# First feed-forward block prepared inside the last attention turn, with masks, layer-norm statistics and the output bias moved as well

**Profiler page.** How to read it: one execution, slowest core, us unless ns; L and a number is a source line. 1 busy time by engine, 2 the same in 40 slices (tenths; PEclk the granted TensorE clock), 3 DMA queues, 4 the chain that set the end, 5 groups by cost and what they waited for, 6 DMA issues and landing times.

```text
span 275.9 us, 4789 instructions
## 1 busy us (share of the span) xinstructions
PE 243.7 (88%) x1712; PEld 151.2 (55%) x1712; DVE 186.1 (67%) x435; ACT 160.6 (58%) x267; POOL 52.5 (19%) x98
## 2 busy tenths in 40 slices
PE   5979989659976599969999999997779999999993
PEld 2667866434322256443554455353367687878882
DVE  0776898788997789998987787799731312424044
ACT  1256544589026993977885886766631775552520
POOL 4265989700000012300500200200200020000000
PEclk9999999957999999999999999999999999999998
DMA  7993990000000000000000000000000000100204
GB/s 219 350 358 72 266 299 34 0 2 0 2 0 0 0 1 2 0 2 1 2 0 0 2 1 2 0 2 0 0 2 0 1 0 2 64 13 2 76 0 152
DMA packets 11827, 13.33 MB, mean 48 GB/s; under 512 B 2741, under 2 KB 10805, under 8 KB 11573
## 3 DMA queue, kind: packets, MB, share of 16 engines
q1 hardware_dynamic: 11804, 13.05, 15.4%
HBM read 10.95 MB, written 2.10 MB: 47 GB/s over the span
## 4 chain that ended last, share of the span: by engine, by line
PE 39%; ACT 5%; DVE 4%; issue 4%; DVEq 0%; ACTq 0%
PE ps L920 15%; PE ps L930 5%; PE ps L752 4%; PE ps L782 3%; PE ps L818 3%; PE ps L730 2%; PE ps L794 2%; ACT big L1130 2%; ACT stage L339 1%; PE ps L349 1%; PE ps L765 1%; DVE big L1607 1%; PE ps L742 1%; PE ps L802 1%; PE ps L810 1%
## 5 line engine op out<-in xcount | busy, mean ns | idle before, releaser
L1594 DVE SCALAR_TENSOR_TENSOR big<-big,mask 128x1024 f32<-128x1024 f32 x40 | 48.6, 1241 | 5.1 <-ACT big L1130 5.0
L1130 ACT ACTIVATE big<-ps,shift_c 128x1024 f32<-128x1024 f32 x40 | 43.5, 1114 | 11.4 <-PE ps L752 10.0
L1216 ACT ACTIVATE big<-ps,b1e 128x512 fp8e4<-128x512 f32 x32 | 21.8, 686 | 28.2 <-PE ps L920 28.2
L920 PE MATMUL ps<-big_r,w1eh 128*128 128x512 f32 x128 | 35.6, 400 | 1.5 <-DVE big_r L1701 1.5
L329 POOL TENSOR_TENSOR nmean<-mv,minus 128x4 f32<-128x4 f32 x12 | 2.4, 200 | 154.4 <-DVE mv L321 154.4
L920 PEld LDWEIGHTS ps<-big_r,w1eh 128*128 128x128 f32 x128 | 23.4, 188 | 6.1 <-issue 1.7
L1701 DVE TENSOR_TENSOR big_r<-ps,big_r 128x256 fp32r<-128x256 f32 (+1 forms) x16 | 6.1, 420 | 22.2 <-ACT big_r L1210 22.2
L1529 DVE TENSOR_SCALAR_CACHE_REDUCE big<-ps,b1i 128x1024 f32<-128x1024 f32 (+1 forms) x17 | 19.7, 1221 | 1.7 <-PE ps L658 1.7
L1711 DVE TENSOR_TENSOR big<-ps,big 128x256 f16<-128x256 f32 x16 | 6.8, 424 | 20.8 <-PE ps L930 20.0
L658 PE MATMUL ps<-r 128*128 128x512 bf16 x64 | 18.3, 432 | 2.0 <-ACT r L1064 1.1
L920 PE MATMUL ps<-big_r,w1el 128*128 128x512 f32 x64 | 19.7, 390 | 0.0
(11 more groups left out here) (184 smaller groups left out, 439.1 us busy)
## 6 DMA issues: line engine op xcount, KB each, us to landing
x_sb<-x SPq DMA_DIRECT2D x4, 512.0 KB, 6.6
big<-w SPq DMA_DIRECT2D x2, 1024.0 KB, 9.8
out<-r SPq DMA_DIRECT2D x4, 512.0 KB, 2.9
big<-maskT SPq DMA_DIRECT2D x1, 1024.0 KB
big<-w_1T SPq DMA_DIRECT2D x1, 1024.0 KB, 13.7
w1e_sb<-w_1T SPq DMA_DIRECT2D x1, 1024.0 KB, 13.5
big<-maskT SPq DMA_DIRECT2D x4, 208.0 KB
wq_sb<-wq1T SPq DMA_DIRECT2D x1, 512.0 KB
```

Of the source, the lines that this page charges most:

```text
L920: last = mm(bank(2 + m % 4, TB), w[:, k, m * P:(m + 1) * P], xn3T[:, r, k, bass.ds(TB * blk, TB)], start=(n == 0), stop=(n == len(terms) - 1))
L1130: nc.scalar.activation(es[:, u], ps[:, 2 * (u % 2):2 * (u % 2) + 2, :], ACT.Exp, scale=HD ** -0.5, bias=shift_c[:]).then_inc(t_exp, 1)
L1216: nc.scalar.activation(h8[:, blk % 2, m, :], ps[:, 2 + m % 4, :], ACT.Relu, bias=b1e[:, m:m + 1], saturate=False).then_inc(f_h8, 1)
L1594: nc.vector.scalar_tensor_tensor(out=es[:, u], in0=es[:, u], scalar=CAP, in1=mask[:, 1 if u < 2 else 0, TB * blk:TB * (blk + 1)].unsqueeze ...
```

**Starting point.**

| what | value |
| --- | --- |
| time, median of 3 runs (lowest, highest) | 280.64 us (277.5, 280.65) |
| profiled execution, time / span | 277.65 / 275.9 us |
| TensorE (PE) busy | 243.7 us, 88% |
| VectorE (DVE) busy | 186.1 us, 67% |
| ScalarE (ACT) busy | 160.6 us, 58% |
| GpSimd (POOL) busy | 52.5 us, 19% |
| attention turns 1, 2 | 133 to 156, 156 to 178.9 us |
| last turn, then its tail with block 0 | 178.9 to 197.3, 197.3 to 219.1 us |
| mean granted TensorE clock, 50 to 60 and 60 to 66 us | 0.77 and 0.53 |

**Task.**

```python
def reference(x, ctx, mask, ...):
    # L0 attention: one head, no scaling
    Q, K, V = ln(x) @ Wq0.T, ctx @ Wk0.T, ctx @ Wv0.T
    x = x + softmax(Q @ K.T) @ V
    # L0 ffn: inputs quantised to uint8 by ONE max over the whole tensor, weights to int8 by row
    h = relu(quant_linear(ln(x), w1_0, b1_0))          # 256 -> 1024
    x = x + quant_linear(h, w2_0, b2_0)                # 1024 -> 256
    # L1 attention: 16 heads of 16, masked, biases bq, bk, bv, bo
    q, k, v = heads(ln(x) @ wq.T + bq), heads(ctx @ wk.T + bk), heads(ctx @ wv.T + bv)
    s = where(mask == 0, -inf, clip(q @ k.T / 4, -100, 100))
    x = x + merge(softmax(s) @ v) @ wo.T + bo
    # L1 ffn: hidden and w2 rounded to fp8 (4, 3), result rounded to 16-bit float
    h = fp8(relu(ln(x) @ w1.T + b1))
    return x + f16(h @ fp8(w2).T + f16(b2))
```

**Patch.** Block 0 of the last feed-forward is normalised, transposed and multiplied from within the last attention turn: its two turns, high and low parts and tiles 0 and 1 take the places that queries have in the other turns (in the buffers `xnTh`, `xnTl`), and tiles 2 to 7 stand between the pieces of the last block's output. The low part of the weights is made in turns 1 and 2. `out_bias` is gone: the bias, spread to all partitions once, is added to `x_sb` by GpSimd. One `bn_stats` reads two tiles interleaved, its even and odd halves being the two tiles, so no aggregation follows. The mask is loaded ahead of the layer 1 weights and turned into bytes in the first attention. Half of the scaling of the probabilities goes from GpSimd to VectorE, the adds of the first attention come two pairs later, one of the first two transposed inputs is copied by VectorE, the bias of the quantised layer is scaled by factors that are ready earlier, and three of seven opening matmuls are dropped. The diff is cut to its core.

```diff
-        def norm_tile_stats(dve, ln, src, t, j):
-            dve.wait_ge(ln.mv, done(ln.mv, t - j))
-            held(dve)
-            nc.vector.bn_stats(st[:, j, :], src[:, bass.ds(t, 1), :]).then_inc(ln.stats, 1)
...
-        def norm_block_stats(dve, ln, blk):
...
-            for j in range(TPB):
-                nc.vector.bn_aggr(mv[:, j, :], st[:, j, :]).then_inc(ln.mv, 1)
-            dve.wait_ge(ln.mv, done(ln.mv, TPB * blk + TPB))
-            nc.vector.tensor_scalar(ve[:, tiles(blk, 0, TPB)], mv[:, :, 1], LN_EPS, None, ALU.add).then_inc(ln.var, 1)
...
+            nc.vector.bn_stats(st[:, 2 * ln.n + blk % 2, i, :], src[:, t:t + 2, :].rearrange("p t d -> p d t")
+                               ).then_inc(ln.stats, 1)
+        def norm_block_var(dve, ln, blk):
+            dve.wait_ge(ln.stats, TPB // 2 * (blk + 1))
+            nc.vector.tensor_scalar(ve[:, tiles(blk, 0, TPB)], tile_stats(ln, blk)[:, :, 2], 1.0 / D, LN_EPS, ALU.mult,
+                                    ALU.add).then_inc(ln.var, 1)
...
+            sp.dma_start(mraw[:, 0, :], maskT[0:KA, :]).then_inc(d_mask, 16)
+            sp.wait_ge(raw_zero, 1)
+            for j in range(HG):
+                sp.dma_start(mraw[QD * j:QD * j + KR, 1, :], maskT[KA:NK, :]).then_inc(d_mrest, 16)
...
-            sp.dma_start(mraw[:, 0, :], maskT[0:KA, :]).then_inc(d_mask, 16)
-            sp.wait_ge(raw_zero, 1)
-            for j in range(HG):
-                sp.dma_start(mraw[QD * j:QD * j + KR, 1, :], maskT[KA:NK, :]).then_inc(d_mask, 16)
...
-            for _ in range(7):
+            for _ in range(4):
...
+                pe.wait_ge(a_scaled, p + 1)
+                pe.wait_ge(a_scaledv, p + 1)
...
-            pe.wait_ge(d_q0, 32)
-            turn0(0)
             pe.wait_ge(p_ke, 1)
             last.then_inc(p_g, 1)
+            pe.wait_ge(d_q0, 32)
+            turn0(0)
...
-                    mm(ps[0:1, 7, D:2 * D], bv1c[:, c:c + 1], wo1_sb[:, c, :], start=(c == 0), stop=False)
-                mm(ps[0:1, 7, D:2 * D], ones_sb[0:1, 0:1], bo1row[0:1, :], start=False, stop=True).then_inc(v_bias, 1)
+                    mm(ps[:, 7, D:2 * D], bv1c[:, c:c + 1].broadcast_to((P, P)), wo1_sb[:, c, :], start=(c == 0), stop=False)
+                mm(ps[:, 7, D:2 * D], ones_sb[0:1, :], bo1row[0:1, :], start=False, stop=True).then_inc(v_bias, 1)
...
-            bias_projection()
             pe.wait_ge(kz_act, 2)
             spread_max(1, 2)
+            bias_projection()
             for b in range(B):
...
+                        if m == 0 and pair == 0:
+                            pe.wait_ge(b_xqTv if h else b_xqT, 1)
+                        elif m == 0:
+                            pe.wait_ge(b_xqT, 2 + h)
...
-            def out_bias(i, blk):
-                pe.wait_ge(q_bo, 4)
-                pe.wait_ge(t_attn, done(t_attn, 2 * blk + i + 1))
-                mm(ps[:, 5 + 2 * i, :], ones_sb[0:2 * QD, :].bitcast(F32R),
-                   bo2[:].unsqueeze(1).broadcast_to((2 * QD, 2, D)), start=True, stop=False, skip_group_check=True)
             def out_part(i, k, blk):
                 pe.wait_ge(t_aTe, 2 * blk + k + 1)
+                if k == 0:
+                    pe.wait_ge(t_attn, done(t_attn, 2 * blk + i + 1))
                 for jj in range(2):
                     last = mm(ps[:, 5 + 2 * i, D * jj:D * (jj + 1)], attnT[:, k, j * P:(j + 1) * P], wo1_sb[:, k, :],
-                              start=False, stop=(k == DC - 1), skip_group_check=True)
+                              start=(k == 0 and jj == 0), stop=(k == DC - 1), skip_group_check=True)
...
+            def first_turn3(i):
+                pe.wait_ge(t_aTe, 2 * (NBLK - 2) + i + 1)
+                for jj in range(2):
+                    j = 2 * i + jj
+                    pe.wait_ge(LN[3].xn, j + 1)
+                    for c in range(DC):
+                        at = P * (2 * c + jj)
+                        last = nc.tensor.transpose(ps[:, turn_bank(i, NBLK), at:at + P],
+                                                   stage[:, j, c * P:(c + 1) * P], idf[:])
+                    last.then_inc(LN[3].T, 1)
+            def hidden(m, blk):
+                pe.wait_ge(f_h8, done(f_h8, FC * blk + m + 1 - 4))
+                if blk == 0:
+                    if m == 0:
+                        pe.wait_ge(e_lo, DC)
+                        pe.wait_ge(LN[3].xnTl, done(LN[3].xnTl, TPB))
+                    if m == 1:
+                        pe.wait_ge(t_x3, done(t_x3, 2 * (NBLK - 1)))
...
+                    high, low = xnTh, xnTl
+                else:
+                    if m == 0:
+                        pe.wait_ge(LN[3].xnTl, done(LN[3].xnTl, TPB * blk + TPB))
...
+                    high, low = (xn3T[:, r, :, TB * blk:TB * (blk + 1)] for r in range(2))
+                terms = [(w, r, k) for w, r in ((w1eh, high), (w1eh, low), (w1el, high)) for k in range(DC)]
+                for n, (w, r, k) in enumerate(terms):
+                    last = mm(bank(relu_bank(m, blk), TB), w[:, k, m * P:(m + 1) * P], r[:, k, :],
+                              start=(n == 0), stop=(n == len(terms) - 1))
+                last.then_inc(f_mm, 1)
...
-                out_bias(0, blk - 1)
                 out_part(0, 0, blk - 1)
                 attn_turn(1, blk - 1)
-                if not last:
+                if last:
+                    first_turn3(0)
+                else:
                     turn(0, blk + 1)
-                out_bias(1, blk - 1)
                 out_part(1, 0, blk - 1)
                 scores(2, b, blk)
-                if not last:
+                if last:
+                    first_turn3(1)
+                else:
                     turn(1, blk + 1)
                 out_part(1, 1, blk - 1)
-                if not last:
+                if last:
+                    hidden(0, 0)
+                else:
                     queries(0, blk + 1)
                 scores(3, b, blk)
-                if not last:
+                if last:
+                    hidden(1, 0)
+                else:
                     queries(1, blk + 1)
...
             def turn3(j, blk):
-                norm_turn(pe, LN[3], TPB * blk + j, j)
...
+                if blk == 1 and j < 2:
+                    pe.wait_ge(f_h8, done(f_h8, 5 + j))
+                if blk == 2 and j == 0:
+                    pe.wait_ge(f_h8, done(f_h8, FC))
+                norm_turn(pe, LN[3], TPB * blk + j, j, 2 if blk == 1 else 0)
...
-            values(1, NBLK - 1)
-            for step, n in ((turn3, 0), (turn3, 1), (out_turn, 0), (turn3, 2), (turn3, 3), (out_turn, 1), (attn_turn, 0),
-                            (hidden, 0), (attn_turn, 1), (out_proj, 0), (hidden, 1), (out_proj, 1), (hidden, 2),
-                            (hidden, 3), (hidden, 4), (turn3, 4), (turn3, 5), (hidden, 5), (turn3, 6), (turn3, 7),
-                            (hidden, 6), (hidden, 7)):
-                if step is turn3:
-                    turn3(n % TPB, n // TPB)
-                else:
-                    step(n, 0 if step is hidden else NBLK - 1)
+            last = NBLK - 1
+            hidden(2, 0)
+            out_turn(0, last)
+            values(1, last)
+            hidden(3, 0)
+            attn_turn(0, last)
+            out_turn(1, last)
+            hidden(4, 0)
+            out_part(0, 0, last)
+            attn_turn(1, last)
+            out_part(1, 0, last)
+            hidden(5, 0)
+            out_part(0, 1, last)
+            out_part(1, 1, last)
+            turn3(0, 1)
+            hidden(6, 0)
+            turn3(1, 1)
+            turn3(2, 1)
+            hidden(7, 0)
+            turn3(3, 1)
...
-                for h in range(2):
+                for h in range(1 if pair == 0 else 2):
...
-                    nc.scalar.copy(bo2[0:1, :], ps[0:1, 7, D:2 * D]).then_inc(q_bo, 1)
-                    nc.scalar.copy(bosum[0:1, :], ps[0:1, 7, D:2 * D]).then_inc(q_bo, 1)
+                    nc.scalar.copy(borow[:], ps[:, 7, D:2 * D]).then_inc(q_bo, 1)
...
+            def first_apply3(j):
+                if j == 0:
+                    act.wait_ge(LN[2].T, done(LN[2].T, NT))
+                    act.wait_ge(LN[3].nmr, 1)
+                norm_apply(act, LN[3], x3, j, j)
+            def first_xn3_hi(i):
+                act.wait_ge(LN[3].T, done(LN[3].T, 2 * i + 2))
+                act.wait_ge(q_mm, done(q_mm, NQ * NBLK))
+                nc.scalar.copy(xnTh[:, :, cols2(i)], turned_pair(i, NBLK)).then_inc(LN[3].xnT, 2)
+            def relu(m, blk):
+                act.wait_ge(f_mm, done(f_mm, FC * blk + m + 1))
+                act.wait_ge(f_out, done(f_out, TPB * (blk - 1)))
+                if blk == 0 and m == 0:
+                    act.wait_ge(d_f1, 48)
+                    act.wait_ge(t_pv, done(t_pv, 2 * (NBLK - 1)))
+                held(act)
+                nc.scalar.activation(h8[:, blk % 2, m, :], ps[:, relu_bank(m, blk), :], ACT.Relu,
```

(181 more changed lines are left out.)

193 lines of the change are left out of this document (73 added, 120 removed).

**Forecast.** TensorE was taken to bound the kernel from 133 us on, except in the last turn and tail; before that VectorE ends many waits. Terms sum to minus 10.0 us of 280.64, leaving 270.6, taken as 270.0 us, range 265.5 to 275.5.

**Effect.** The kernel now needs 3.0% less time.

The changed kernel takes 270.42 us (median, 270.12 to 270.97) against 279.31 us for the kernel before in the same comparison: ratio 0.9696, 95% interval 0.9642 to 0.9749. The prediction was 270.0 us with a range of 265.5 to 275.5. The profiled executions have spans of 275.9 us before and 267.1 us after, 8.8 us less.

What follows compares the result with a forecast made beforehand.

Steps and rivals of the forecast that it cites:

- the placing that the title names: Last attention turn and tail: block 0's work and 1.7 us fewer bias passes, some 3 us left idle: minus 4 us.
- The bias passes out of turns 1 and 2: Turns 1 and 2, taken as bound by TensorE: four bias passes of 0.43 us leave, minus 1.7 us.
- turn 0's last chain: Turn 0, before 133 us: its last chain loses the aggregation, 0.39 us, and the bias row: minus 0.8 us.
- the four statistics blocks after the quantised stage: After the quantised stage: four statistics blocks, each 0.39 us less, give about 1 us.
- the chain to the scale: Quantised stage: the shorter chain to its scale gives 0.5 us more.
- the way from it to the second: Quantised stage: one of two copies and the masks leave, its first reduction then waits for TensorE: minus 1.2 us.
- the masks at 2.36 us ahead of the first reduction: Quantised stage: 2.36 us of masks leave ahead of its first reduction, counted with a copy in minus 1.2 us.
- the shorter wait for scaled probabilities: First attention: splitting the scaling shortens TensorE's 1.56 us wait; with adds and masks now there, minus 0.8 us.
- The way to a slower kernel: Whole kernel: the 10 us are lost and 2 added, 282 us; chance of slower 0.02.
- statistics that cost double when read with a stride: Part of the case for 282 us: pair statistics read with a stride cost double.
- slower masked products: Part of the case for 282 us: GpSimd's bias additions slow VectorE's masked products in every turn.
- masks that delay the first attention: Part of the case for 282 us: the mask work delays the first attention.

Runs made afterwards that it cites:

- the tail undone: Against the changed kernel, block 0 of the last feed-forward is again prepared and multiplied after the last turn, low weights made in the last turn: 274.26 us, ratio 0.9867.

**Why the prediction was right, and where it was not.**

**The main cause.** 5.0 of the 8.8 us come from the placing that the title names, the first feed-forward block prepared and begun inside the last attention turn. From the last turn's start to the first output of the last feed-forward the kernel before took 56.14 us and the changed one 51.12; with the placing alone undone it was 56.13 again, and the whole kernel took 274.26 us against 269.52. The prediction said that TensorE stands idle there for 5.15 us because the last turn has nothing to prepare and the tail waits on short chains, that block 0's work fits into it, and that 4 us would come back. The mechanism is right and the term was 1 us small. It was added up as 5.15 us idle plus 1.7 us of bias passes less 3 us that stay idle. Measured over that stretch, idle time went from 5.20 to 2.62 us and busy time from 49.80 to 47.38, 2.4 us less, so both parts were sized somewhat low. With the placing undone and the passes gone, TensorE was busy 47.94 us and idle 7.06: there the passes gave nothing, and the placing alone took 4.4 us of idle and 0.6 us of busy time away. What the passes give once the stretch is filled was not run. The prediction counted all four as lying on the chain that ended last; three of them did (181.55, 205.31 and 209.03 us). Of the 2.62 us that stay, 1.36 are one wait. The row names the ReLU of an earlier tile, which had ended at 211.57 us; what ended last before the matmuls is VectorE's low part of block 1's last transposes, at 212.28:

```profile
211.86 0.42 DVE L1788 TENSOR_TENSOR big_r<-ps,big_r 128x256 fp32r<-128x256 f32 x1 [1.06 <-ACT big_r L1289]
212.39 1.16 PE L884 MATMUL ps<-big_r,w1eh 128*128 128x512 f32 x4 [1.36 <-ACT big L1180]
```

**The bias passes out of turns 1 and 2: the step that failed.** The prediction took TensorE, busy 22.5 of 22.9 us in a turn, as what sets its length, and counted minus 1.7 us for four passes of 0.43 us. Both turns together went from 45.86 to 45.76 us. In turn 2, and in turn 1 of the kernels without low weights there or without GpSimd's additions, a turn is 22.52 to 22.54 us with TensorE busy 21.5, so at best 0.35 to 0.45 us of each 0.86 came off and the rest became idle time. In turn 2 most of it is one wait of the scores for an exponential of ScalarE (before, then after):

```profile
163.92 1.14 PE L752 MATMUL ps<-r,kz 32*128 32x512 f32 x8 [0.19 <-ACT big L1130]
```

```profile
159.90 1.14 PE L760 MATMUL ps<-r,kz 32*128 32x512 f32 x8 [0.80 <-ACT big L1196]
```

So the chain of scores and exponentials is next in line, at about 22.5 us. And turn 1 gave 0.7 us back. GpSimd's additions of block 0 pushed its cast of the weights back by 4 us, onto two masked products (3.45 instead of 2.35 us); behind them VectorE made the low weights (1.2 us), and TensorE then waited 0.77 us for VectorE's low parts. Leaving out either the additions or the low weights brought turn 1 from 23.22 to 22.5 us; turn 2, which has both but no cast, was 22.53. The cast was not moved by itself, so its part is argued.

**Turn 0 and the statistics: priced, and worth nothing.** 0.8 us for turn 0's last chain and 1 us for the four statistics blocks after the quantised stage were forecast. The bias row and the aggregation are gone from turn 0's last chain: its last masked product started 0.11 us behind turn 1's first transposes before, and 0.76 us ahead of them after. But turn 1 of the kernel before was only 0.10 us longer than its turn 2, so nearly all of that had been slack. The stage from the second maximum to turn 1 took 48.44 us before, and 48.34 to 48.59 us in four profiles with the new statistics: the changed kernel twice, the one without additions and the one with the scaling back on GpSimd. In the other three the clock was at 0.50 once more between 89 and 97 us, and the stage took 49.50 to 50.66. VectorE saved the aggregations, but what TensorE waits for in that stage is the residual addition of the quantised layer and the low parts, with the same idle times in both traces (before, then after):

```profile
118.94 0.66 PE L841 MATMUL ps<-idf,stage 128*128 128x128 f32 x4 [1.31 <-DVE x_sb L1576]
...
121.81 0.73 PE L730 MATMUL ps<-xnTh,wqh 128*128 128x512 f32 x2 [1.15 <-DVE xnTl L1587]
```

```profile
115.01 0.66 PE L845 MATMUL ps<-idf,stage 128*128 128x128 f32 x4 [1.31 <-DVE x_sb L1654]
...
117.88 0.72 PE L738 MATMUL ps<-xnTh,wqh 128*128 128x512 f32 x2 [1.15 <-DVE xnTl L1665]
```

**The stages before 85 us: 4.1 us, where 2.5 were forecast.** The first maximum came 2.8 us earlier (forecast 1.3 with the chain to the scale), the way from it to the second was 1.3 us shorter (forecast 1.2). The sum is near, the reasons are partly others. I had put the masks at 2.36 us ahead of the first reduction; put back there they cost 1.65 us, but the first attention was then 1.2 to 1.9 us shorter, so moving them was worth about nothing. I had put the shorter wait for scaled probabilities down to the split between two engines; with both halves back on GpSimd the first maximum was no later (48.88 us) and the wait stayed away. The traces show the scaling ahead of the power on GpSimd (1.01 us) and shorter statistics on VectorE (0.7 us) in its place; no run takes these apart. What the prediction did not see at all is that GpSimd's work slowed VectorE's small steps in the scale chain. With the quantised weights alone back at the early place, the way from the first to the second maximum took 30.10 instead of 29.12 us, as two scale steps of 0.23 us took 0.68 and 0.77 beside what then came on GpSimd. In the changed kernel the weights are written later, from 55.21 us, and two steps for the bias behind the quantised input take 0.59 and 0.55 us there, against 0.22 and 0.17 in that run. Rows of before, where GpSimd writes these weights from 51.79 us, and of after:

```profile
51.79 1.20 POOL L1276 TENSOR_SCALAR r<-big 128x512 bf16<-128x512 f32 x2
51.86 0.57 DVE L1477 TENSOR_TENSOR xmax<-rowmax,rstd 128x16 f32<-128x16 f32 x1 [0.35 <-POOL nmr L334]
...
52.46 0.55 DVE L1478 TENSOR_TENSOR xmax<-xmax,nmr 128x16 f32<-128x16 f32 x1
```

```profile
49.79 0.17 DVE L1557 TENSOR_TENSOR xmax<-rowmax,nmean 128x16 f32<-128x16 f32 x1
...
50.02 0.20 DVE L1559 TENSOR_TENSOR xmax<-xmax,rstd 128x16 f32<-128x16 f32 x1
```

From the last sum (49.06 and 47.80 us) to the maximum it was 3.98 us before and 2.46 after; 0.75 us of the difference are these two steps. That GpSimd's weights slowed them is read from the two traces and not isolated: in the run just named GpSimd came to the second half of the weights at 49.97 us, when the two steps were all but over. How the 1.3 us ahead of that sum divide among the order on GpSimd, the later additions and the opening matmuls stays open too. So does the share of TensorE's clock in the second way: it was 0.50 from 56 to 65 us before and 1.00 there after.

**The way to a slower kernel.** The forecast named statistics that cost double when read with a stride: this did not happen, as 24 pair readings took 0.70 us each, less than the two of 0.42 us that each replaced. It named slower masked products: real, 2.5 us of VectorE's time in all, but 0.7 us of the kernel's, and those with the cast and the low weights. It named masks that delay the first attention: real, 1.2 to 1.9 us, and made good behind it.

**The number.** The whole came out at 270.42 us for a forecast of 270.0, and this closeness is partly luck. The forecast took 10.0 us off 280.64 us, the median of three runs then known, and rounded on to 270.0; in the comparison the kernel before had 279.31 and the change took 8.9 us off. Within the sum, 5.0 us for 4 in the tail and 4.1 for 2.5 before 85 us made up for 0.1 instead of 1.7 in the two turns and about nothing instead of 1.8 for turn 0 and the statistics. The rest behind the first output was 0.3 us longer, which no run explains.

**What to carry to other kernels.**

A stretch of a pipeline that has "no next block" is the first place to look for idle time of the engine that bounds the rest. Here filling it gave 5.0 us, 2.6 us of idle time stayed, and a pass taken off that engine gave nothing as long as the stretch was not filled. Where an engine is busy 98% of a stage, a second chain may stand a few tenths behind it, so a pass taken off that engine is worth at most the distance to that chain. When two engines share something, look at what runs beside the short steps of a chain and not only at their own lengths, and price a moved piece of work at the place that it comes to as well as at the one that it leaves.

**What the runs showed of the hardware.**

**VectorE beside GpSimd.** The masked product takes 1.22 us alone, 1.50 to 1.56 us beside GpSimd's additions, and up to 2.33 us beside its cast of the weights. Steps of 16 elements per partition took 0.57 us beside its quantised weights and 0.17 us without. The Trainium skill, on the page "SBUF — State Buffer", section "Who interferes with whom", says that VectorE and GpSimd share one pair of ports, and that a VectorE instruction with two SBUF inputs contends with a GpSimd instruction that reads SBUF. By that rule, this trace agrees for the masked product, which reads `big` and the mask; the scale steps at 0.68 and 0.77 us have one tensor input and columns, and were slowed too, beside a GpSimd subtraction of 1.41 us.

**A slow stretch of TensorE's clock moves about.** Before, the granted clock was 0.50 from 56 to 65 us, in part beside VectorE's masks, though the first three of VectorE's reductions behind them waited for TensorE, 1.35 us together. After, it stayed at 1.00 there and fell to 0.50 at about 80 us, behind 2.27 us in which TensorE waited for the second maximum. The first sixteen matmuls of the quantised second layer show it (before, then after):

```profile
87.60 3.70 PE L708 MATMUL ps<-r,w2qT 128*128 128x512 bf16 x16 [0.86 <-DVE r L1560]
```

```profile
84.57 4.67 PE L716 MATMUL ps<-r,w2qT 128*128 128x512 bf16 x16
```

That slow stretch cost 0.2 us at most, as TensorE then waits for VectorE, 1.42 us ahead of the next transposes in place of 3.21, and these start 11.27 us behind the second maximum in place of 11.06. In the runs with late masks and with early weights the clock was low at 52 to 55 and 57 to 59 us and in both again at 90 to 96 us, around and behind an idle time of 3.21 us, where TensorE is dense, and the stage took 50.6 instead of 48.4 us. With the tail undone it was low at 81 to 84 us and once more at 92 to 94 us, and the stage took 49.50. The idle time ahead does not tell where it falls: before, TensorE stood idle for 2.02 and 3.21 us at the same two places and kept 1.00. What decides it stays open. So 2 us of a kernel's time can hang on where the low level (1.2 of 2.4 GHz) falls, and single stages told these kernels apart better than their whole times. The Trainium skill, "TensorE: Matmul & The Clock Gate", section "Wait — 56ns, not 53.3ns?", gives 426.7 ns from start to start of matmuls with 512 columns at the low level; in the low stretch of the kernel before the weight loads of such matmuls follow one another at 61.35, 61.78 and 62.20 us, which agrees.
